# Projections of depth 192: the short second matmuls of two projections side by side on the two halves of the array

## The chip, the cores and the metric

The kernel runs on the 8 cores of one Trainium2 chip. Each core works alone on 8 of the 64 images, with all the weights. The metric is the device time in microseconds of the slowest core. Engines are called as in the profile: PE is TensorE (PEld its weight loads), DVE is VectorE, ACT is ScalarE, POOL is GpSimd, SP issues DMAs.

## What is computed

A small vision tower: patch embedding to rows of 192 numbers, an attention with 12 heads of 64, a quantised gated FFN, a second attention with 12 heads of 16 (rotary), a third attention inside a mixture-of-experts block, and the 8 experts. The parts that the change touches are the projections of a normalised row of 192 numbers:

```python
q = jnp.einsum('bsd,hde->bshe', x, W_Q) + b_Q      # first attention, d = 192, h*e = 768; k and v alike
...
q, k, v = x @ Wq.T, x @ Wk.T, x @ Wv.T             # second attention, 192 -> 192 each
...
qkv = (x @ Wqkv).reshape(B, T, 3, H, HD)           # third attention, 192 -> 3 * 192
```

All three are in float32.

## The kernel before

A core's 8 images of 37 tokens stand as 4 row tiles of 74 rows (R = 74); two tiles form a half of 148 columns (HALF). The array contracts over at most 128 rows, so a projection of depth 192 is two matmuls into the same PSUM place: dimensions 0 to 127, and then 128 to 191.

`turn_rows` (L535) transposes a tile of normalised rows `y`, which DVE's `ln_apply` (L1147) or `affine` (L1157, L1162) writes, into PSUM, and ACT copies it to `xf` (L860). For the second matmul it transposes columns 64 to 191 of `y`, so that rows 64 to 127 of `xf[:, 1]` hold dimensions 128 to 191 and rows 0 to 63 hold dimensions 64 to 127 again. The weights w1 and w3 have dimensions 128 to 191 in rows 64 to 127 of their second half; rows 0 to 63 are zeroed by POOL (L377, L378), and the second matmul runs over all 128 rows. In the trace w1 and w3 are both called `w`.

`by_columns` (L545 the first matmul, L546 the second) gives 128 output columns of a projection for a half: stationary operand 128 x 128 of weights, 148 columns moving. `by_rows` (L549, L550) has the tile's 74 columns of `xf` stationary and 384 or 192 columns of weights moving. One float32 matmul of the program is two MATMUL instructions in the trace.

- `queries_keys0(half)`: 4 groups of 3 `by_columns` with w1, keys and queries of the first attention in turn; `values0(i)`: 2 `by_rows` of width 384 for a tile.
- `projections1(half)`: 3 `project` calls of 3 `by_columns` (keys, swapped keys, queries), then 2 `by_rows` of width 192 (values). DVE multiplies keys and swapped keys by the rotary tables (L1316), each as soon as it is there, POOL adds them (L450), then DVE makes `Qz` from the queries (3 operations, L1324). `scores1` (L731) waits for `Qz`, keys and values.
- `projections2(half)`: queries, keys, values in that order. ACT makes `Qz` (4 operations, L1049) once the queries are there, then copies keys (L1054) and values (L1021). `scores2` (L752, L755) waits for all three.

The order of work is written out by hand per engine (`ORDER`), and each engine goes through its list strictly. On PE it is in part "... qk0.1 scores0.01 turn0.0 qk0.3 ... down.01 turn3.0 hturn.2 turn3.1 hturn.3 proj1.1 down.23 scores1.01 turn3.23 proj1.3 scores1.2 ... turn5.01 proj2.1 turn5.23 scores2.0 proj2.3 scores2.12 ...". `values0` of tiles 0, 1 and 2, 3 runs within scores0 of tile 1 and ahead of scores0 of tile 2.

`scores0(i)` (L592, L596) has 12 float32 matmuls over 64 rows only, which alternate between rows 0 to 63 and rows 64 to 127 of the array and between two PSUM banks. `shares(e)` (L822) has matmuls over 8 rows between the experts' matmuls over 128 rows (L796, L805 to L810).

Of the kernel before, what the change touches and what calls it, by code (L numbers as in the profile page):

```python
# [107 lines left out]
def build_program(nc, t):  # L108
    ctx = ExitStack()
    with ctx:  # L110
# [172 lines left out]
        C = signals("const", "fill zeros posb masks identb bo1")  # L283
# [18 lines left out]
        A1 = signals("attn1", "q k ksw qz ks kt v vo ones s own0 own gel wt pt pv o ot oto op res")  # L302
        A2 = signals("attn2", "q k qz kt v vo s less exp turn pt pv o ot oto op res")
# [10 lines left out]
        def cols(i):  # L314
            return slice(i * R, (i + 1) * R)
# [203 lines left out]
        def _(pe):  # L519
# [10 lines left out]
            def turn_rows(L, i):  # L530

                pe.wait_ge(*after(L, "y", i))
                for c in range(2):
                    a = c * (K0 if L == L6 else K1)
                    tr = nc.tensor.transpose(ps[:, 2 * i, c * R:(c + 1) * R], y[:, i, a:a + 128], ident[0:R, 0:R])  # L535
                tr.then_inc(COLS[i // 2]["tr"], 1)
# [7 lines left out]
            def by_columns(bank, a, w, c, at):  # L544
                nc.tensor.matmul(ps[:, bank, a:a + HALF], w[:, 0, c:c + 128], xf[:, 0, at], start=True, stop=False)  # L545
                return nc.tensor.matmul(ps[:, bank, a:a + HALF], w[:, 1, c:c + 128], xf[:, 1, at], start=False, stop=True)  # L546

            def by_rows(bank, a, w, c, width, i):
                nc.tensor.matmul(ps[0:R, bank, a:a + width], xf[:, 0, cols(i)], w[:, 0, c:c + width], start=True, stop=False)  # L549
                return nc.tensor.matmul(ps[0:R, bank, a:a + width], xf[:, 1, cols(i)], w[:, 1, c:c + width],  # L550
                                        start=False, stop=True)


            def queries_keys0(half):

                pe.wait_ge(*after(L1, "xt", 2 * half + 1))
                if half == 0:
                    pe.wait_ge(C["zeros"], 2)
                else:
# [10 lines left out]
            def values0(i):  # L570
# [7 lines left out]
                for b in range(2):  # L578
                    mm = by_rows(4 + 2 * (i % 2) + b, 0, w1, 4 * VH + b * VH, VH, i)
# [101 lines left out]
            def project(bank, c, half):  # L681
                for m in range(3):
                    mm = by_columns(4 * half + bank, m * HALF, w3, c + 128 * m, half_cols(half))
                return mm

            def values(bank, c, half):
                for s in range(2):
                    mm = by_rows(4 * half + bank, s * D, w3, c, D, 2 * half + s)
                return mm
# [24 lines left out]
            def projections1(half):  # L714
# [139 lines left out]
        def _(act):  # L854
# [190 lines left out]
            def keys_values2(half):  # L1045
# [7 lines left out]
                act.wait_ge(A2["k"], half + 1)  # L1053
                nc.scalar.copy(KT1[:, :, half_cols(half)], ps[:, 4 * half + 1, 0:3 * HALF].rearrange("p (c r) -> p c r", c=3)  # L1054
                               ).then_inc(A2["kt"], 1)
                values_out(A2, 2, half)
# [72 lines left out]
        def _(dve):  # L1129
# [15 lines left out]
            def ln_apply(L, src, dst, i):  # L1145
                dve.wait_ge(*after(L, "rstd", i))
                nc.vector.tensor_scalar(dst[:, i, 0:D], src[:, i, :], mv[:, i, 0:1], rstd[:, i:i + 1], ALU.subtract, ALU.mult  # L1147
                                        ).then_inc(LN[i]["y"], 1)

            def affine(L, i):  # L1150
# [4 lines left out]
                parts = ((0, D, 0),) if L == L5 else ((0, D, 0), (K0, D, D))  # L1155
# [152 lines left out]
            def queries_keys1(half):  # L1308
# [5 lines left out]
                for part, (dst, there) in enumerate(((kc, "k"), (ks, "ksw"))):  # L1314
                    dve.wait_ge(A1[there], half + 1)
# [210 lines left out]
def lay_out(i):  # L1526
# [12 lines left out]
    a["w1"] = k2(np.concatenate([k[:, 0:VH], q[:, 0:VH], k[:, VH:], q[:, VH:], v], axis=1))  # L1539
# [22 lines left out]
    a["w3"] = k2(np.concatenate([heads(q, swapped(q)), heads(k, k), heads(swapped(k), swapped(k)), v,  # L1562
# [28 lines left out]
```

## Time and profile before

| | us |
|---|---|
| median of 3 runs (lowest, highest) | 285.76 (284.48, 286.26) |
| span of the profiled execution (slowest core, core 6) | 286.2 |
| spans of the other cores | 272.2 to 283.8 |
| PE busy on core 6 | 246.5 (86%) |
| DVE, ACT, POOL busy on core 6 | 173.4, 128.4, 119.6 |

PE, DVE, ACT and POOL busy times are of instructions, which overlap on PE: a matmul's record is longer than the distance to the next one. The distance between starts is what a matmul costs in a row of matmuls. The trace also holds the clock granted to TensorE as a share of full speed: 1.00 (2.4 GHz), 0.50 (1.2 GHz), and on some cores 0.81.

### The profile page before, as it was taken

To read this page: it belongs to the slowest core of one execution; us is meant where nothing else is said; L and a number is where in the kernel's file an instruction comes from. 1 tells how busy PE (TensorE), PEld (TensorE's weight loads), DVE (VectorE), ACT (ScalarE), POOL (GpSimd) and SP (SyncE) were. 2 spreads that over 40 slices of the span, in tenths; PEclk is the share of its full clock that TensorE was granted. 3 is DMA by queue.
4 is the path that set the end of the run, shared out by engine and by line. 5 is a ranking of instruction groups with operands and counts; after the bars stand their busy time and mean duration, and the time that the engine had idled before them with its cause. 6 is when DMAs were issued, how large, how long until landed. Compare 5 with 4: busy or idle time off the path is not lost.

```text
span 286.2 us, 4577 instructions; the slowest of 8 cores (272.2 to 286.2 us)
## 1 busy us (share of the span) xinstructions
PE 246.5 (86%) x1688; PEld 215.1 (75%) x1688; DVE 173.4 (61%) x385; ACT 128.4 (45%) x283; POOL 119.6 (42%) x162
## 2 busy tenths in 40 slices
PE   3907899999994499968788999996797999999994
PEld 3807759669961288847677899994797999999994
DVE  0035150149579826789978128248736899999574
ACT  1000327744158522812102468421476778876552
POOL 8206023050268603392126005414269698887000
PEclk9975988888888558886555788657587999999999
DMA  7995998000000000006000000240003425500001
GB/s 179 240 266 185 201 221 330 1 0 2 3 2 0 0 2 0 0 0 196 0 0 0 2 0 2 64 131 1 1 2 136 150 101 192 184 12 1 2 0 32
DMA packets 6753, 20.34 MB, mean 71 GB/s; under 512 B 1396, under 2 KB 3124, under 8 KB 6412
## 3 DMA queue, kind: packets, MB, share of 16 engines
q1 hardware_dynamic: 5916, 18.63, 21.6%
q0 software_dynamic: 384, 0.84, 1.3%
q10 hardware_dynamic: 432, 0.59, 0.8%
q8 instruction: 13, 0.21, 0.3%
q14 instruction: 8, 0.07, 0.1%
HBM read 19.83 MB, written 0.23 MB: 70 GB/s over the span
## 4 chain that ended last, share of the span: by engine, by line
PE 73%; DVE 13%; DMA 6%; issue 3%; ACT 2%; POOL 2%; SPq 1%; DVEq 0%; POOLq 0%; ACTq 0%
PE ps L796 12%; PE ps L545 7%; PE ps L546 7%; DMA mask_in<-in_masks_dram 6%; PE ps L694 6%; PE ps L549 3%; PE ps L550 3%; PE ps L805 3%; PE ps L615 3%; PE ps L626 3%; PE ps L755 3%; PE ps L642 3%; PE ps L709 3%; DVE Pt L1348 2%; PE ps L807 2%
## 5 line engine op out<-in xcount | busy, mean ns | idle before, releaser
L1461 DVE TENSOR_TENSOR gl<-graw,gh 128x296 fp32r<-128x296 f32 x48 | 40.0, 833 | 9.5 <-ACT gh L1102 8.9
L466 POOL TENSOR_TENSOR e1l<-est,e1h 128x768 fp32r<-128x768 f32 x16 | 30.2, 1907 | 25.0 <-ACT e1h L999 25.0
L796 PE MATMUL ps<-xT,e1h 128*128 128x296 f32 x144 | 36.2, 316 | 0.0
L545 PE MATMUL ps<-xf,w 128*128 128x148 f32 x108 | 29.5, 364 | 1.5 <-ACT xf L860 1.4
L796 PE MATMUL ps<-xT,e1l 128*128 128x296 f32 x96 | 28.8, 311 | 0.0
L1096 ACT ACTIVATE graw<-ps 128x296 f32<-128x296 f32 x48 | 20.1, 418 | 18.9 <-PE ps L796 18.7
L546 PE MATMUL ps<-xf,w 128*128 128x148 f32 x108 | 28.5, 354 | 0.0
L796 PEld LDWEIGHTS ps<-xT,e1h 128*128 128x128 f32 x144 | 26.5, 203 | 0.2 <-issue 0.2
L386 POOL TENSOR_TENSOR vare<-mv,eps_ln 74x1 f32<-74x1 f32 x24 | 4.9, 203 | 50.4 <-DVE mv L1143 50.2
L694 PEld LDWEIGHTS ps<-V,Pt 74*74 74x74 f32 x192 | 21.2, 213 | 5.4 <-issue 3.2
L545 PEld LDWEIGHTS ps<-xf,w 128*128 128x128 f32 x108 | 22.8, 251 | 2.5 <-ACT xf L860 2.3
L694 PE MATMUL ps<-V,Pt 74*74 74x17 f32 x192 | 21.1, 261 | 3.7 <-DVE Pt L1348 3.7
L1192 DVE TENSOR_REDUCE peak<-ps 74x12 f32<-74x888 f32 x8 | 8.6, 1076 | 24.0 <-PE ps L755 12.8
L1454 DVE TENSOR_TENSOR graw<-graw,ps 128x296 f32<-128x296 f32 x48 | 21.6, 452 | 2.5 <-PE ps L822 2.4
L546 PEld LDWEIGHTS ps<-xf,w 128*128 128x128 f32 x108 | 22.9, 250 | 0.0
L1102 ACT CAST gh<-graw 128x296 fp32r<-128x296 f32 x48 | 20.9, 435 | 3.1 <-DVE graw L1454 2.2
L535 PE MATMUL ps<-ident,y 74*128 74x74 f32 x32 | 6.1, 304 | 16.1 <-DVE y L1147 11.7
L796 PEld LDWEIGHTS ps<-xT,e1l 128*128 128x128 f32 x96 | 19.3, 201 | 0.0
L535 PEld LDWEIGHTS ps<-ident,y 74*128 74x128 f32 x32 | 4.4, 184 | 18.3 <-issue 8.3
L472 POOL TENSOR_TENSOR e<-est,e 128x384 fp32r<-128x384 f32 x16 | 17.6, 1100 | 0.0
L805 PE MATMUL ps<-gh,e 128*128 128x296 f32 x48 | 15.6, 326 | 1.5 <-DVE gl L1461 1.5
L807 PE MATMUL ps<-gl,e 128*128 128x296 f32 x48 | 14.7, 306 | 0.0
(197 smaller groups left out, 591.7 us busy)
## 6 DMA issues: line engine op xcount, KB each, us to landing
est<-in_moe_dram SPq DMA_DIRECT2D x8, 768.0 KB, 5.1
est<-in_moe_dram SPq DMA_DIRECT2D x8, 576.0 KB, 6.4
w<-in_w_dram SPq DMA_DIRECT2D x1, 1152.0 KB, 12.7
win_in<-in_win_dram SPq DMA_DIRECT2D x1, 1024.0 KB, 7.9
w<-in_w_dram SPq DMA_DIRECT2D x5, 192.0 KB, 4.6
xp<-in_x_dram SPq DMA_DIRECT2D x3, 296.0 KB, 6.3
wtok<-in_wtok_dram ACTq DMA_DIRECT2D x3, 192.0 KB, 5.0
wo<-in_wo_dram SPq DMA_DIRECT2D x1, 576.0 KB, 14.1
```

The costliest lines, as they stand in the source:

```text
L466: nc.gpsimd.tensor_tensor(e1l[:, c, :], raw, e1h[:, c, :].bitcast(F32), ALU.subtract).then_inc(W["el"], 1)
L472: nc.gpsimd.tensor_tensor(e2[:, k, D + K1:2 * D], raw[:, :, 0:K0], e2[:, k, 0:K0].bitcast(F32), ALU.subtract).then_inc(W["el"], 1)
L545: nc.tensor.matmul(ps[:, bank, a:a + HALF], w[:, 0, c:c + 128], xf[:, 0, at], start=True, stop=False)
L546: return nc.tensor.matmul(ps[:, bank, a:a + HALF], w[:, 1, c:c + 128], xf[:, 1, at], start=False, stop=True)
L694: mm = nc.tensor.matmul(ps[0:R, 2 * i, n * (HE + 1):(n + 1) * (HE + 1)], Pt1[:, i, n * R:(n + 1) * R], V1[:, i, n, :], start=True, stop=True)
L796: mm = nc.tensor.matmul(ps[:, j % 4, 0:N], wt, xT[:, k, :], start=(n == 0), stop=(n == 4))
L805: nc.tensor.matmul(ps[:, 4, 0:N], w2[:, k, 0:K0], high, start=first, stop=False)
L807: nc.tensor.matmul(ps[:, 4, 0:N], w2[:, k, 0:K0], low, start=False, stop=last)
L1096: nc.scalar.activation(graw[:, j % RING, :], ps[:, j % 4, 0:N], ACT.Gelu).then_inc(X["gelu"], 1)
L1102: nc.scalar.copy(gh[:, j % 3, :], graw[:, j % RING, :]).then_inc(X["gh"], 1)
L1454: nc.vector.tensor_tensor(graw[:, j % RING, :], graw[:, j % RING, :], ps[:, 6 + j // FM % 2, 0:N], ALU.mult).then_inc(X["gate"], 1)
L1461: nc.vector.tensor_tensor(gl[:, j % 3, :], graw[:, j % RING, :], gh[:, j % 3, :].bitcast(F32), ALU.subtract).then_inc(X["gl"], 1)
```

## The change

The weights w1 and w3 hold dimensions 128 to 191 in both halves of their second part, and so does `xf`: DVE writes columns 128 to 191 of `y` a second time, and `turn_rows` takes columns 128 to 255. The second matmul is over 64 rows, and those of two projections stand on rows 0 to 63 and rows 64 to 127. The order of matmuls is: first matmul of A, first of B, second of A on rows 0 to 63, second of B on rows 64 to 127. Keys and queries of the first attention are taken in twos, keys and swapped keys of the second, queries and keys of the third; values take two column ranges or two tiles. In `projections1` the queries' three second matmuls and the values' two alternate, after all their first ones, and the queries' last is the last of all. Signals that came apart come together. POOL's two memsets go; the DMAs of the second parts carry 128 rows instead of 64.

```diff
-                sp.dma_start(w1[K1:128, 1, part], t["w1"][K1:128, 1, part]).then_inc(w1_in[c], 16)
+                sp.dma_start(w1[:, 1, part], t["w1"][:, 1, part]).then_inc(w1_in[c], 16)
...
-            sp.dma_start(w3[K1:128, 1, :], t["w3"][K1:128, 1, :]).then_inc(IN["w3"], 16)
+            sp.dma_start(w3[:, 1, :], t["w3"][:, 1, :]).then_inc(IN["w3"], 16)
...
-            nc.gpsimd.memset(w1[0:K1, 1, :], 0.0).then_inc(C["zeros"], 1)
-            nc.gpsimd.memset(w3[0:K1, 1, :], 0.0).then_inc(C["zeros"], 1)
...
-                    tr = nc.tensor.transpose(ps[:, 2 * i, c * R:(c + 1) * R], y[:, i, a:a + 128], ident[0:R, 0:R])
+                    tr = nc.tensor.transpose(ps[:, 2 * i, c * R:(c + 1) * R], y[:, i, c * K0:(c + 1) * K0], ident[0:R, 0:R])
...
+            def upper(bank, a, w, c, at, first):
+                return nc.tensor.matmul(ps[:, bank, a:a + HALF], w[:, 0, c:c + 128], xf[:, 0, at], start=first, stop=False)
+
+            def lower(group, bank, a, w, c, at, last):
+                rows = slice(K1 * group, K1 * group + K1)
+                return nc.tensor.matmul(ps[:, bank, a:a + HALF], w[rows, 1, c:c + 128], xf[rows, 1, at], start=False, stop=last)
+
+            def two_by_columns(places, w, first, last, at):
+                for bank, a, c in places:
+                    upper(bank, a, w, c, at, first)
+                for g, (bank, a, c) in enumerate(places):
+                    mm = lower(g, bank, a, w, c, at, last)
+                return mm
...
-                for n in range(4):
+                for n in (0, 2):
                     pe.wait_ge(w1_in[n], 32)
+                    pe.wait_ge(w1_in[n + 1], 32)
                     for m in range(3):
-                        mm = by_columns(4 * half + n, m * HALF, w1, n * VH + m * 128, half_cols(half))
-                    mm.then_inc(A0["qk"], 1)
+                        places = [(4 * half + n + g, m * HALF, n * VH + g * VH + m * 128) for g in range(2)]
+                        mm = two_by_columns(places, w1, m == 0, m == 2, half_cols(half))
+                    mm.then_inc(A0["qk"], 2)
...
-                for b in range(2):
-                    mm = by_rows(4 + 2 * (i % 2) + b, 0, w1, 4 * VH + b * VH, VH, i)
+                mm = two_by_rows([(4 + 2 * (i % 2) + b, 4 * VH + b * VH) for b in range(2)], w1, VH, i)
...
-                project(1, KK3, half).then_inc(A1["k"], 1)
-                project(2, KS3, half).then_inc(A1["ksw"], 1)
-                project(0, Q3, half).then_inc(A1["q"], 1)
-                values(3, V3, half).then_inc(A1["v"], 1)
+                project_two((1, 2), (KK3, KS3), half).then_inc(A1["k"], 1)
+                at = half_cols(half)
+                for m in range(3):
+                    upper(4 * half, m * HALF, w3, Q3 + 128 * m, at, m == 0)
+                for s in range(2):
+                    nc.tensor.matmul(ps[0:R, 4 * half + 3, s * D:s * D + D], xf[:, 0, cols(2 * half + s)], w3[:, 0, V3:V3 + D],
+                                     start=(s == 0), stop=False)
+                lower(0, 4 * half, 0, w3, Q3, at, False)
+                nc.tensor.matmul(ps[0:R, 4 * half + 3, 0:D], xf[K1:128, 1, cols(2 * half)], w3[K1:128, 1, V3:V3 + D],
+                                 start=False, stop=False)
+                lower(0, 4 * half, HALF, w3, Q3 + 128, at, False)
+                nc.tensor.matmul(ps[0:R, 4 * half + 3, D:2 * D], xf[K1:128, 1, cols(2 * half + 1)], w3[K1:128, 1, V3:V3 + D],
+                                 start=False, stop=True).then_inc(A1["v"], 1)
+                lower(0, 4 * half, 2 * HALF, w3, Q3 + 256, at, True).then_inc(A1["q"], 1)
...
-                project(0, Q4, half).then_inc(A2["q"], 1)
-                project(1, K4, half).then_inc(A2["k"], 1)
-                values(2, V4, half).then_inc(A2["v"], 1)
+                project_two((0, 1), (Q4, K4), half).then_inc(A2["q"], 1)
+                for s in range(2):
+                    row_upper(4 * half + 2 + s, w3, V4, D, 2 * half + s)
+                for s in range(2):
+                    mm = row_lower(s, 4 * half + 2 + s, w3, V4, D, 2 * half + s)
+                mm.then_inc(A2["v"], 1)
...
+                if L in (L1, L3):
+                    nc.vector.tensor_scalar(dst[:, i, D:2 * K0], src[:, i, K0:D], mv[:, i, 0:1], rstd[:, i:i + 1],
+                                            ALU.subtract, ALU.mult)
...
-                parts = ((0, D, 0),) if L == L5 else ((0, D, 0), (K0, D, D))
+                parts = ((0, D, 0), (K0, D, D))
```

## Rows read from the trace of the kernel before

**Rows 1.** The spans and clocks of the cores, the fastest and the slowest.
```profile
core 0: 272.2 us, clock 0.873
core 6: 286.2 us, clock 0.793
```

**Rows 2.** The page: chain that ended last by engine; granted clock and DMA rate in 40 slices.
```profile
PE 73%; DVE 13%; DMA 6%; issue 3%; ACT 2%; POOL 2%; SPq 1%; DVEq 0%; POOLq 0%; ACTq 0%
...
PEclk9975988888888558886555788657587999999999
...
GB/s 179 240 266 185 201 221 330 1 0 2 3 2 0 0 2 0 0 0 196 0 0 0 2 0 2 64 131 1 1 2 136 150 101 192 184 12 1 2 0 32
```

**Rows 3.** Chain in order of time (start, length, what), core 6: two MATMULs of values0.
```profile
57.34 0.79 PE ps L550 x2
```

**Rows 4.** Timeline of PE, core 6 (start, length, count): projections at granted clock 0.81.
```profile
121.24 0.48 PE L546 MATMUL ps<-xf,w 128*128 128x148 f32 x2
121.54 0.48 PE L545 MATMUL ps<-xf,w 128*128 128x148 f32 x2
...
122.75 0.57 PE L549 MATMUL ps<-w,xf 128*74 128x192 f32 x2
123.15 0.57 PE L550 MATMUL ps<-w,xf 128*74 128x192 f32 x2
```

**Rows 5.** Timeline of PE, core 6: scores0, matmuls over 64 rows.
```profile
33.65 0.69 PE L592 MATMUL ps<-key_cols,query_rows 71*74 71x444 f32 x2 [0.77 <-ACT QT L886]
34.27 1.18 PE L596 MATMUL ps<-KT,QT 64*74 64x74 f32 x24
35.38 0.69 PE L592 MATMUL ps<-key_cols,query_rows 71*74 71x444 f32 x2
```

**Rows 6.** The same timeline, asked for 34.2 to 34.3 us alone.
```profile
33.95 0.40 PE L592 MATMUL ps<-key_cols,query_rows 71*74 71x444 f32 x1
34.27 0.31 PE L596 MATMUL ps<-KT,QT 64*74 64x74 f32 x2
```

**Rows 7.** Timeline of PE, core 6, clock 1.00: shares between the experts' matmuls.
```profile
221.69 0.30 PE L796 MATMUL ps<-xT,e1h 128*128 128x296 f32 x1
221.83 0.30 PE L796 MATMUL ps<-xT,e1l 128*128 128x296 f32 x1
222.06 0.53 PE L822 MATMUL ps<-weT,select 8*128 8x296 f32 x2
...
222.76 0.30 PE L806 MATMUL ps<-gh,e 128*128 128x296 f32 x1
```

**Rows 8.** Timeline of PE, core 6: first matmuls after a pause, clock 0.50.
```profile
153.43 0.86 PE L545 MATMUL ps<-xf,w 128*128 128x148 f32 x2 [0.37 <-ACT xf L860]
154.08 0.70 PE L546 MATMUL ps<-xf,w 128*128 128x148 f32 x2
```

**Rows 9.** Timelines of DVE and PE, core 6: queries of the second attention and scores1.
```profile
109.92 2.14 DVE L1324 TENSOR_TENSOR Qz<-ps,rope_q 128x592 f32<-128x592 f32 x3 [1.20 <-PE ps L546]
122.97 2.14 DVE L1324 TENSOR_TENSOR Qz<-ps,rope_q 128x592 f32<-128x592 f32 x3 [1.20 <-PE ps L546]
...
112.17 3.85 PE L731 MATMUL ps<-Qz,KT 128*74 128x296 f32 x16
```

**Rows 10.** Timelines of ACT and PE, core 6: first half of projections2 and scores2.
```profile
156.79 2.20 ACT L1049 ACTIVATE Qz<-ps,quarter 128x444 f32<-128x444 f32 x4 [3.42 <-PE ps L546]
...
161.59 0.43 PE L752 MATMUL ps<-key_cols,query_rows 71*74 71x444 f32 x1 [0.41 <-ACT V L1021]
```

**Rows 11.** Timeline of DVE, core 6: ln_apply of 192 columns and the operation after it.
```profile
100.16 0.37 DVE L1147 TENSOR_SCALAR y<-h,mv,rstd 74x192 f32<-74x192 f32 x1
100.44 0.49 DVE L1297 TENSOR_SCALAR q<-t 74x512 bf16<-74x512 f32 x1
```

**Rows 12.** Timelines of POOL and PE, core 6: a removed memset, the first projection.
```profile
4.52 2.04 POOL L377 MEMSET w<- 64x2304 f32 x1
...
23.96 0.86 PE L545 MATMUL ps<-xf,w 128*128 128x148 f32 x2 [0.37 <-ACT xf L860]
```

More of the change, by code:

```diff
@@ L282, in build_program @@
         e_in = [sem(f"in_e{e}") for e in range(2)]
-        C = signals("const", "fill zeros posb masks identb bo1")
+        C = signals("const", "fill posb masks identb bo1")
         W = signals("weights", "eh el")
@@ L301, in build_program @@
         F = signals("ffn0", "xn zn ss1 rms1 ds1 t1 q1 tr1 q1T up sg z ss2 rms2 ds2 t2 q2 tr2 q2T down res")
-        A1 = signals("attn1", "q k ksw qz ks kt v vo ones s own0 own gel wt pt pv o ot oto op res")
-        A2 = signals("attn2", "q k qz kt v vo s less exp turn pt pv o ot oto op res")
+        A1 = signals("attn1", "q k qz ks kt v vo ones s own0 own gel wt pt pv o ot oto op res")
+        A2 = signals("attn2", "q qz kt v vo s less exp turn pt pv o ot oto op res")
         RT = signals("router", "lo rh rl select hx hxt resB logits raw k2 ex we weT weTh weTl")
@@ L533, in turn_rows @@
                 for c in range(2):
-                    a = c * (K0 if L == L6 else K1)
-                    tr = nc.tensor.transpose(ps[:, 2 * i, c * R:(c + 1) * R], y[:, i, a:a + 128], ident[0:R, 0:R])
+                    tr = nc.tensor.transpose(ps[:, 2 * i, c * R:(c + 1) * R], y[:, i, c * K0:(c + 1) * K0], ident[0:R, 0:R])
                 tr.then_inc(COLS[i // 2]["tr"], 1)
@@ L540, in _ @@
                 turn_rows(L1, i)
[L544 to L550, printed above, removed]
-                                        start=False, stop=True)
+            def upper(bank, a, w, c, at, first):
+                return nc.tensor.matmul(ps[:, bank, a:a + HALF], w[:, 0, c:c + 128], xf[:, 0, at], start=first, stop=False)
@@ new lines, in row_upper, with row_lower, two_by_rows @@
+            def row_upper(bank, w, c, width, i):
+                return nc.tensor.matmul(ps[0:R, bank, 0:width], xf[:, 0, cols(i)], w[:, 0, c:c + width], start=True, stop=False)
+            def row_lower(group, bank, w, c, width, i):
+                rows = slice(K1 * group, K1 * group + K1)
+                return nc.tensor.matmul(ps[0:R, bank, 0:width], xf[rows, 1, cols(i)], w[rows, 1, c:c + width],
+                                        start=False, stop=True)
+            def two_by_rows(places, w, width, i):
+                for bank, c in places:
+                    row_upper(bank, w, c, width, i)
+                for g, (bank, c) in enumerate(places):
+                    mm = row_lower(g, bank, w, c, width, i)
+                return mm
@@ L554, in queries_keys0 @@
             def queries_keys0(half):
                 pe.wait_ge(*after(L1, "xt", 2 * half + 1))
-                if half == 0:
-                    pe.wait_ge(C["zeros"], 2)
-                else:
+                if half == 1:
                     pe.wait_ge(A0["vo"], 2)
-                for n in range(4):
+                for n in (0, 2):
                     pe.wait_ge(w1_in[n], 32)
+                    pe.wait_ge(w1_in[n + 1], 32)
                     for m in range(3):
-                        mm = by_columns(4 * half + n, m * HALF, w1, n * VH + m * 128, half_cols(half))
-                    mm.then_inc(A0["qk"], 1)
+                        places = [(4 * half + n + g, m * HALF, n * VH + g * VH + m * 128) for g in range(2)]
+                        mm = two_by_columns(places, w1, m == 0, m == 2, half_cols(half))
+                    mm.then_inc(A0["qk"], 2)
@@ L678, in down_tensor, with project_two @@
                 mm.then_inc(F["down"], 1)
-            def project(bank, c, half):
+            def project_two(banks, columns, half):
                 for m in range(3):
[L683 to L688, printed above, removed]
+                    places = [(4 * half + bank, m * HALF, c + 128 * m) for bank, c in zip(banks, columns)]
+                    mm = two_by_columns(places, w3, m == 0, m == 2, half_cols(half))
                 return mm
@@ L1052, in keys_values2 @@
                         scale=quarter[:, n:n + 1]).then_inc(A2["qz"], 1)
-                act.wait_ge(A2["k"], half + 1)
                 nc.scalar.copy(KT1[:, :, half_cols(half)], ps[:, 4 * half + 1, 0:3 * HALF].rearrange("p (c r) -> p c r", c=3)
                                ).then_inc(A2["kt"], 1)
-                values_out(A2, 2, half)
+                act.wait_ge(A2["v"], half + 1)
+                nc.scalar.copy(V1[:, 2 * half:2 * half + 2, :, 0:HE],
+                               ps[0:R, 4 * half + 2:4 * half + 4, 0:D].rearrange("p s (n e) -> p s n e", n=NH)
+                               ).then_inc(A2["vo"], 1)
             def router_ready(i):
@@ L1313, in queries_keys1 @@
                     dve.wait_ge(IN["rope"], 16 * 6)
-                for part, (dst, there) in enumerate(((kc, "k"), (ks, "ksw"))):
-                    dve.wait_ge(A1[there], half + 1)
+                dve.wait_ge(A1["k"], half + 1)
+                for part, dst in enumerate((kc, ks)):
                     op = nc.vector.tensor_tensor(dst[:, :, half_cols(half)].rearrange("p c (s r) -> p c s r", s=2),
@@ L1538, in lay_out @@
     q, k, v = (i[f"L0_attn_W_{c}"].transpose(1, 0, 2).reshape(D, NH * HD) for c in "QKV")
-    a["w1"] = k2(np.concatenate([k[:, 0:VH], q[:, 0:VH], k[:, VH:], q[:, VH:], v], axis=1))
+    a["w1"] = k192(np.concatenate([k[:, 0:VH], q[:, 0:VH], k[:, VH:], q[:, VH:], v], axis=1))
     a["b_qk"] = np.ascontiguousarray(np.concatenate(
@@ L1561, in lay_out @@
     q4, k4, v4 = (i["L1_ffn_Wqkv"][:, c * D:(c + 1) * D] for c in range(3))
-    a["w3"] = k2(np.concatenate([heads(q, swapped(q)), heads(k, k), heads(swapped(k), swapped(k)), v,
+    a["w3"] = k192(np.concatenate([heads(q, swapped(q)), heads(k, k), heads(swapped(k), swapped(k)), v,
                                    heads(q4, None), heads(k4, None), v4], axis=1))
```

## The prediction

> **What bounds the kernel now.** I read the cores' spans first: core 6 sets the time at 286.2 us, and core 0 is 14 us ahead with a higher clock [rows 1]. So the sum is made on core 6, with its clocks. Its span is 0.4 us above the median of the runs, 285.76; I put the changes on the median. The chain that ended last shows what this core waits for: PE carries 73% of it, DVE 13%. The clock line shows 5 for 1.2 GHz and 8 for 0.81: the four stretches with projections lie at both [rows 2]. So a matmul more or less is mostly on the path, and the question is what one costs.
>
> At 1.2 GHz the first two MATMULs over 148 columns after a pause take 0.65 us from start to start; their record is 0.16 longer than the next, an exposed load of weights, so in a row two take 0.49 and one takes T = 0.247 [rows 8]. At 0.81 the starts of two are 0.30 apart, T = 0.151 [rows 4]. The values' MATMULs take 0.197 each at width 192 [rows 4] and 0.394 at width 384 [rows 3], at 0.81.
>
> **Two matmuls side by side.** The kernel already has such matmuls: scores0 alternates 64-row matmuls on the two halves. The query of a tenth of a microsecond shows two of them starting at 34.27 together [rows 6]. All 24 and one change back take 34.27 to 35.38, 1.11 us [rows 5]. 74 columns take 0.076 at this clock (0.151 x 74 / 148): twelve steps are 0.91, 24 steps would be 1.82. So two halves really run at once, and the four MATMULs of two second matmuls should take 2T instead of 4T. Each matmul is two MATMULs of one half in program order; had they kept that order strictly, the first would have started alone.
>
> The same rows show a price. Going back to 128 rows costs at most 1.11 - 0.91 = 0.20 us; some of it is a small offset in each pair, and I take 0.16. Going in: the second L592 starts 0.30 after the first [rows 5, 6], of which 0.06 is the first's exposed load, so it streams for about 0.24 and could be followed at 34.19; the first 64-row pair starts at 34.27 and has an exposed load of its own, 0.06, so 0.14 to 0.16. About 0.10 of each change is the array running empty and 0.06 the load of 74 columns of weights. With 128 columns of weights, shares gives it directly at full clock: from the last L796 at 221.83 to L806 at 222.76 are four MATMULs (that one, L822 twice, one L805) that in a row would take 0.135 to 0.14 each (221.69 to 221.83), 0.54; they take 0.93, so 0.195 for each of two changes [rows 7]. An exposed load of 128 float32 columns is 0.16 at 1.2 GHz (0.86 against 0.70) [rows 8]; by the clock that is 0.10 at 0.81, and I take 0.11. I call the price of one change of row count S and take S = 0.10 + 0.11 = 0.21 at 0.81, 0.16 for the values (74 stationary columns), and 0.29 at 1.2 GHz (the 0.10 scaled half way to the lower clock, plus 0.16). Its bounds are 0.16, as if 128 columns cost as 74 do, and 0.32.
>
> The Trainium skill (TensorEngine Tiling (Array Packing), Key Properties) says that changing the tiling mode, not just the tile, drains the engine; the trace agrees, with the 0.15 to 0.20 above. The page names a speedup of up to 2x for depth up to 64; with no price on the change, my sum would come out as the first rival below.
>
> **The change part by part.** One unit is first A, first B, second A, second B: 8T before, 4T + S + 2T + S after. It saves 2T and costs 2S.
>
> - Keys and queries of the first attention, first half: 6 units, five at 1.2 GHz: 5 x (0.58 - 0.49) + (0.42 - 0.30) = +0.6. The DVE copy ahead (below) +0.1. Sum +0.7. Second half, 6 units at 0.81: 6 x 0.12 = +0.7.
> - values0, four tiles: 2 x 0.394 - 2 x 0.16 = 0.47 saved each, -1.9.
> - projections1, first half. Keys and swapped keys: two units at 1.2 GHz, one at 0.81, +0.3. Queries before: 12 T = 1.81. Now they end the stage: 6 T first, 4 x 0.197 of values' first, S, then 6 T second, beside which the values' 4 x 0.197 run: 0.91 + 0.79 + 0.21 + 0.91 = 2.8, so +1.0. DVE makes Qz only from the ready queries, and scores1 starts at 112.17 right behind it (109.92 + 2.14) [rows 9]. With +0.3 from DVE ahead, scores1 starts 1.6 later. PE itself is ready earlier and idles. Second half: 3 x 0.12 + 1.0 + 0.15 = +1.5; Qz at 122.97 waits for the queries likewise [rows 9], and behind it in DVE's list stand the ratios and reciprocals that carry the chain to 143. The joint signal for keys costs nothing in the first half: two operations of 0.6 are done before the queries are.
> - projections2, first half. Two more operations of 64 columns for each of two tiles ahead of it, +0.6. Before, ACT starts Qz 3.4 after the first matmul (153.43 to 156.79), beside the keys' matmuls, and scores2 starts at 161.59 behind its copy of the values [rows 8, 10]. Now queries and keys come together after 18T + 5S = 5.9, and 0.5 for the start and the last result, so ACT starts at 154.0 + 6.4 = 160.4 and needs 2.1 + 0.5 + 0.5 = 3.1: scores2 at 163.5, +1.9 with the 0.6. Second half: 3 x 0.12, and the values 2 x 0.197 less, 2 x 0.16 more, together +0.3; ACT's late end lies beside scores2 of tile 1, 2.3 us.
> - DVE's copy: a 192-column TENSOR_SCALAR lets the next operation start 0.28 later [rows 11]; 64 columns lie between 0.1 and 0.28, I take 0.15 for these and 0.15 to 0.2 for the affine ones. In the first attention and at y3.0, y3.1, y3.3 they are on the path.
> - The two memsets (2.04 us each, from 4.52) are over long before PE's first projection at 23.96, which waits for xf from ACT [rows 12]. Nothing is gained. The DMAs carry 1.18 MB more (64 x 2 x 2304 x 4 bytes); PE does not wait for weights at 23.96, and w3 is used at 102. Cost 0; were PE to wait for it, the first four parts of w1 (0.4 MB of it) would cost 2 us at some 200 GB/s [rows 2].
>
> Sum: 0.7 - 1.9 + 0.7 + 1.6 + 1.5 + 1.9 + 0.3 = +4.8. 285.8 + 4.8 = 290.6 us.
>
> **The rivals.**
>
> *Changes are free, faster.* If the array went from 128 to 64 rows with no pause here (S = 0), each of some 60 changes would give its 0.2 to 0.3 back, 13.4 in all: 285.8 + 4.8 - 13.4 = 277.2. For it: two halves do run at once. Against: both kinds of change in the trace pay, in every one of them that I looked at. It decides once the mean S is below two thirds of mine, 0.14. Chance 0.12.
>
> *Changes are cheap, same.* If S is 0.16 everywhere, the lower bound, 60 changes give back 4 us: about 286.5. Chance 0.12.
>
> *Strictly in order.* If the second MATMUL of A keeps those of B from passing it, a pair takes 3T. One T more in each unit, 0.39 in each values0, 0.2 in each mixed part: +6.8, 297.4. Against it is the common start at 34.27 [rows 6]. The Trainium skill (TensorE: Matmul & The Clock Gate, Part 3) has the MATMULs start and end strictly in program order; by that rule this rival would hold. The two starts together at the head of the group do not bear it out. Chance 0.08.
>
> *The clock.* PE now idles ahead of scores1 and scores2. If 10 us of PE's work at 0.81 ran at 1.2 GHz, that is 10 x (0.81 / 0.50 - 1) = +6: 297. Chance 0.08. Or core 6 is granted full clock as core 0 is; then the next slowest core, 283.8 in span, sets the time: 288 to 289. Chance 0.06.
>
> **How the numbers follow.** Forecast 290.6, chance 0.54. The range of 282 to 297 takes in the cheap changes and leaves out the free ones (0.12) and most of strict order. A measurement can tell about 1% here, so same is 282.9 to 288.6: cheap changes, the better clock and the low edge of the forecast, 0.2. Faster 0.14, slower 0.66.
>
> **What would show it.** In the new trace: the four second MATMULs of a unit start in two pairs T apart; between the last first one and the first pair there is T + 0.2 or more, and again on the way back; a unit of keys and queries in the second half takes 1.33 us instead of 1.21. values0 takes 2.7 us a tile instead of 3.15. DVE's Qz starts 1 us or more later after the first projection matmul; ACT's Qz in projections2 starts 6.4 after it instead of 3.4. Wrong would be no gap between first and second matmuls, or single starts T apart.

## The result, and the profile after

The changed kernel took 294.89 us, median of 4 runs (290.72 to 298.46); the kernel before, on the same chip, 285.12 (284.25 to 286.26). With disturbed runs left out the ratio is 1.0252, 95% interval 1.0185 to 1.032. The profiled execution took 290.7 us, and all eight cores ended within 4.4 us of each other; before, core 0 was 14 us ahead [rows 1]. The two profiled executions are the longest of the four of before (286.26) and the shortest of the four after (290.72), so they show less of the difference than the medians do.

The cores of the changed kernel, fastest and slowest:

```profile
core 0: 284.3 us, clock 0.814
core 7: 288.7 us, clock 0.817
```

The page of the changed kernel (PE's busy share and granted clock in 40 slices of 7.2 us, then the chain that ended last, by engine):

```profile
PE   0927999989993488868898999999498999999994
...
PEclk9985557999999557995755579955669999999999
...
PE 61%; DVE 17%; ACT 8%; DMA 6%; issue 5%; POOL 2%; SPq 1%; DVEq 0%; POOLq 0%
```

Two things have moved. ACT and "issue" carry 13% of the chain instead of 5% [rows 2], and the clock line has a longer low stretch at the start: 5557, on this core 1.2 GHz from 20 to 47 us, where the line of before has 75, from 19 to 29 us on core 6. PE's busy digits there are 7, then 9: the clock is low while the engine works, not because it stands still.

The chain of waits of the changed kernel, core 7 (start, length, what), at the first projections (clock 0.50), at the second half of the first attention (clock 1.00), and at its third tile:

```profile
24.37 1.35 PE ps L541 x4
25.73 0.80 PE ps L545 x4
26.52 1.28 PE ps L541 x4
27.81 0.80 PE ps L545 x4
...
50.63 1.90 ACT wq_in L894 x2
52.53 0.83 ACT wq_out L894 x2
53.37 6.10 issue
59.46 0.41 POOL wall L414
...
60.42 2.09 ACT win_in L900
62.51 0.92 ACT wout_in L900
63.43 0.69 ACT V L920
64.12 0.14 issue
64.25 0.60 PE ps L607 x2
...
121.81 0.70 PE ps L541 x4
122.51 0.45 PE ps L545 x4
```

L541 is a first matmul over 128 rows, L545 a second one over 64, L607 the start of `scores0`. A unit (two projections, one group of 128 columns) is 1.28 + 0.80 = 2.08 us at 1.2 GHz and 0.70 + 0.45 = 1.15 at full clock. The rows of 50.63 to 64.25 are work that PE waits for: ACT sums the absolute weights of the next layer, POOL adds them over the partitions (the 6.10 of "issue" and `wall`), ACT scales the weights, and only then copies the values out of the banks that `scores0` of tile 2 needs.

PE's timeline, asked for stretches around the second matmuls:

```profile
25.66 0.62 PE L545 MATMUL ps<-xf,w 64*128 64x148 f32 x2
...
26.07 0.46 PE L545 MATMUL ps<-xf,w 64*128 64x148 f32 x2
```

Two start at 25.66 and two at 26.07. The last first matmul starts at 25.27 (the same timeline), so the first pair comes 0.39 after it where a next matmul in a row would come after T = 0.247, and its record is 0.16 longer than the second pair's: an exposed load, as the working had it.

The two pairs start 0.41 apart, which is T and this load; in a row of units the load shows once in each direction.

The timelines of DVE and ACT, for the queries of the second and third attention (before: [rows 9, 10]):

```profile
113.79 2.14 DVE L1353 TENSOR_TENSOR Qz<-ps,rope_q 128x592 f32<-128x592 f32 x3 [2.27 <-PE ps L545]
...
163.74 2.20 ACT L1073 ACTIVATE Qz<-ps,quarter 128x444 f32<-128x444 f32 x4 [6.41 <-PE ps L545]
```

DVE's Qz starts 9.9 after the first projection matmul (103.92) instead of 7.8; ACT's starts 6.4 after its own (157.38) instead of 3.4.

### The profile page after: what moved, and what is told of

Read it like the earlier page. It is cut to its first block, busy times and chain, and to the rows that moved or that the text cites. A ratio compares the mean times of both kernels' runs of the same rounds, so it can differ in the third digit from the quotient of the medians.

```text
span 288.7 us, 4593 instructions; the slowest of 8 cores (284.3 to 288.7 us)
## 1 busy us (share of the span) xinstructions
PE 244.9 (85%) x1688; PEld 201.1 (70%) x1688; DVE 176.8 (61%) x401; ACT 127.6 (44%) x283; POOL 115.8 (40%) x160
## 4 chain that ended last, share of the span: by engine, by line
PE 61%; DVE 17%; ACT 8%; DMA 6%; issue 5%; POOL 2%; SPq 1%; DVEq 0%; POOLq 0%
PE ps L820 12%; PE ps L541 8%; DMA mask_in<-in_masks_dram 6%; PE ps L705 5%; PE ps L545 5%; PE ps L829 3%; PE ps L831 2%; DVE Pt L1377 2%; PE ps L830 2%; PE ps L833 2%; PE ps L834 2%; PE ps L641 2%; PE ps L657 2%; PE ps L611 2%; PE ps L720 1%
## 5 line engine op out<-in xcount | busy, mean ns | idle before, releaser
L1490 DVE TENSOR_TENSOR gl<-graw,gh 128x296 fp32r<-128x296 f32 x48 | 40.9, 851 | 6.9 <-ACT gh L1128 5.9
L541 PE MATMUL ps<-xf,w 128*128 128x148 f32 x108 | 28.3, 402 | 1.3 <-ACT xf L884 1.1
L541 PEld LDWEIGHTS ps<-xf,w 128*128 128x128 f32 x108 | 20.8, 256 | 6.6 <-issue 4.6
L531 PE MATMUL ps<-ident,y 74*128 74x74 f32 x32 | 6.7, 322 | 15.7 <-DVE y L1176 11.0
L545 PE MATMUL ps<-xf,w 64*128 64x148 f32 x108 | 18.7, 420 | 0.0
L1212 DVE TENSOR_TENSOR KT<-ps,bqk 128x444 f32<-128x444 f32 x4 | 2.5, 620 | 21.1 <-PE ps L545 21.1
L545 PEld LDWEIGHTS ps<-xf,w 64*128 64x128 f32 x108 | 11.3, 240 | 5.8 <-issue 5.8
```

What stands on the lines that cost most here:

```text
L541: return nc.tensor.matmul(ps[:, bank, a:a + HALF], w[:, 0, c:c + 128], xf[:, 0, at], start=first, stop=False)
L545: return nc.tensor.matmul(ps[:, bank, a:a + HALF], w[rows, 1, c:c + 128], xf[rows, 1, at], start=False, stop=last)
L1490: nc.vector.tensor_tensor(gl[:, j % 3, :], graw[:, j % RING, :], gh[:, j % 3, :].bitcast(F32), ALU.subtract).then_inc(X["gl"], 1)
```

## The experiments

They came in three batches. In every batch the kernel before ran beside the others (285.12, 283.61, 284.69 and 285.78 us, the first with the changed kernel). Beside the changed kernel its four runs took 284 to 286 us; of the 30 runs in the three batches seven took 275 to 276 and the others 282 to 293. Against those seven even the changed kernel's two shortest runs (290.7 and 292.1) are some 16 us slower, not 10. Two theories stood at first. **Price**: each change of row count costs S, later queries and keys cost their waits, and that is all. **Clock**: these small stops also keep TensorE at 1.2 GHz, and what PE saves or loses shifts where its clock falls.

```text
kernel                     time us, median (range)   span of a core, median   us at 1.2 GHz *
before                     285.12 (284.3 to 286.3)   272.8                     77
after                      294.89 (290.7 to 298.5)   288.0                     102
copies_only                287.64 (287.2 to 292.4)   283.8                     77
values_only                288.65 (286.0 to 294.4)   283.3                     94
full_rows                  289.44 (287.7 to 300.8)   285.4                     90
grouped                    290.38 (289.0 to 299.5)   286.4                     89
first_only                 284.46 (283.3 to 285.7)   279.6                     92
later_only                 299.71 (295.5 to 301.7)   291.1                     92
before_values_first        275.72 (274.2 to 276.6)   271.9                     78
copies_values_first        281.03 (277.8 to 287.1)   274.7                     72
values_only_values_first   285.38 (281.5 to 286.1)   276.4                     78
grouped_values_first       283.47 (282.8 to 284.6)   280.1                     92
full_rows_values_first     289.12 (281.8 to 294.6)   280.2                     75
after_values_first         291.07 (290.6 to 295.3)   286.8                     106
* of a core, until 225 us, median of the 8 cores of the profiled run, summed from the clock steps
```

The kernel's time is that of its slowest core, and one core with a late fall of the clock sets it. So the column of core spans (all cores of all runs) says more about what an edit costs. For before it is 272.8 over its 30 runs in these batches, so a typical core loses 15.2 us by the whole change. The last column does not count time at 0.81.

**The copies alone, and the new order alone.** copies_only is the kernel before with weights and columns in both halves; every second matmul stays over 128 rows.

```diff
-                    a = c * (K0 if L == L6 else K1)
+                    a = c * K0
+                if L in (L1, L3):
+                    nc.vector.tensor_scalar(dst[:, i, D:2 * K0], src[:, i, K0:D], mv[:, i, 0:1], rstd[:, i:i + 1],
+                                            ALU.subtract, ALU.mult)
-                parts = ((0, D, 0),) if L == L5 else ((0, D, 0), (K0, D, D))
+                parts = ((0, D, 0), (K0, D, D))
```

> The kernel before with only what lies around the matmuls: DVE writes columns 128 to 191 of y twice, the transpose takes columns 128 to 255, the second parts of w1 and w3 come by DMA over 128 rows (the upper 64 of them zeros), the memsets are gone. The matmuls and their order are those of before. My theory (DVE's extra operations 0.1 + 0.3 + 0.15 + 0.6 us on the path, DMA and memsets nothing): +1.2 us, 286.3. A rival (the larger DMAs hold up something that I took for covered): 2 us or more, with a later first projection or a later scores0 of tile 2. In both, TensorE's clock rises at 28 to 30 us as before.

full_rows is the changed kernel with its second matmuls over 128 rows (the other half's weights are zeros), so it has the new order but no new change of row count.

```diff
-                return nc.tensor.matmul(ps[:, bank, a:a + HALF], w[rows, 1, c:c + 128], xf[rows, 1, at], start=False, stop=last)
+                return nc.tensor.matmul(ps[:, bank, a:a + HALF], w[:, 1, c:c + 128], xf[:, 1, at], start=False, stop=last)
```

> The changed kernel in everything but the number of rows: the second matmuls run over all 128 rows, with zero weights in rows 0 to 63, in the new order and with the new joint signals. It has no change of row count in the projections and nothing side by side. Theory of the changes' price (S = 0.2 to 0.3 us each, about what the side by side saves): about as slow as the changed kernel, 290 to 292, of which 1.2 are DVE's copies and some 4.5 the later queries (scores1 1.5 later in each half, scores2 1.3). Rival, the clock: in the changed kernel the clock rises at 42 to 47 us, before at 28 to 30. If the stops at the changes hold the clock down, it rises at 28 to 30 here, and scores0 of tile 0 starts at 34 instead of 37 to 38. If the joint order held it down, it rises late here too.

Measured: 287.64 and 289.44. In both the clock rises from 1.2 GHz at 26 to 30 us, as before; in the changed kernel it does so at 42 to 47 on all eight cores. So neither the copies nor the order keeps it down. But four cores of copies_only (two more are at 0.81) and five of full_rows fall back to 1.2 GHz at 57 to 60 us, all but one of them for 17 to 24 us, and this hid what the copies themselves cost.

**Fewer changes of row count, and the values alone.** grouped is the changed kernel with all six first matmuls of a pair of projections ahead of all six second ones: one change each way in place of three, 32 fewer in all. values_only is copies_only with `values0` on halves.

```diff
+            def three_by_two(rounds, w, at):
+                for m, places in enumerate(rounds):
+                    for bank, a, c in places:
+                        upper(bank, a, w, c, at, m == 0)
+                for m, places in enumerate(rounds):
+                    for g, (bank, a, c) in enumerate(places):
+                        mm = lower(g, bank, a, w, c, at, m == 2)
```

> The changed kernel with fewer changes of row count: for each pair of projections all six first matmuls, then all six second ones on the two halves, so 2 changes per pair of projections instead of 6. 32 changes fewer in all. Theory of the changes' price: 32 times 0.2 to 0.3, 8 us on PE, of which some 6 on the path: 4 to 7 us below the changed kernel. If stops also hold the clock down, it rises earlier than 42 us, and another 2 to 4 us come back in the first stage. Rival (the changes are cheap and the later queries are the cause): within 1.5 us of the changed kernel.

> copies_only with one part of the change: the values of the first attention, four tiles, with their second matmuls on the two halves (384 columns each, so each change of row count is paid by a longer matmul). My theory: PE saves 0.47 us in each tile, so up to 1.9 us against copies_only. Rival: from the values of tile 1 on, ACT's sums of absolute weights, POOL's sum over partitions and ACT's scaling (about 14 us from the copy of the values to scores0 of tile 2) set the time where the clock is full, so only the first two tiles gain, 0.9 us or less.

Measured: 290.38 and 288.65. grouped is 4.5 us below the changed kernel, as expected; values_only gains nothing on copies_only. In grouped the clock rises at 27 to 30 us: it is the many stops of the units that hold it down, not 64-row matmuls as such. `values0` of tile 2 starts at 48.2 us instead of 56.7 (median of the cores), but `scores0` of tile 2 at 58.0 instead of 62.0: the weight scaling of ACT and POOL bounds it, half of what PE had gained goes into waiting, and then the clock falls at 55 to 59 on all eight cores. The gain up to there is lost after it.

**The wait taken away.** In ACT's list the scaling of the weights (`weight0.1`) is swapped with the copies of the values for tiles 2 and 3 (`scores0.2`), in the kernel before and in grouped.

```diff
-qk0_out.3 turn0_out.01 weight0.1 scores0.2 exp0.23
+qk0_out.3 turn0_out.01 scores0.2 weight0.1 exp0.23
```

> The kernel before with one swap in ACT's list: the copies of the values of tiles 2 and 3 stand ahead of the scaling of the FFN weights, where they stood behind it. So scores0 of tile 2 no longer waits for POOL's sum over partitions and ACT's 3 us of scaling. Theory of the idle wait (in the traces so far a core whose PE idles between 50 and 60 us is granted 1.2 GHz for 17 to 24 us from 55 to 60 us on, and reaches the second attention 8 to 11 us later): scores0 of tile 2 starts 0.5 to 2 us earlier, fewer cores take that fall than with the kernel before, and the time goes down towards 275, the lowest run of before. Rival (the fall has nothing to do with the wait): as many cores with the fall, and less than 1 us gained.

> The grouped kernel (all six first matmuls of a pair of projections, then all six second ones on two halves) with the same swap in ACT's list. In the grouped kernel PE reached the values of tile 2 at 48 us but scores0 of tile 2 only at 58, and 7 of 8 cores fell to 1.2 GHz at 55 to 58. Theory of the idle wait: scores0 of tile 2 starts at 53 to 55 us, the fall goes on most cores, and the time is 5 us or more below the grouped kernel, 280 to 285. Rival (what costs is in the projections of the later stages): 1 us or less.

The chain of before on core 1, and of before_values_first on core 0, ahead of `scores0` of tile 2:

```profile
45.15 6.73 issue
51.87 0.41 POOL wall L417
...
52.83 2.09 ACT win_in L876
54.92 0.92 ACT wout_in L876
55.84 0.69 ACT V L896
56.53 0.14 issue
56.66 0.60 PE ps L592 x2
```

```profile
55.15 0.65 PE ps L550 x2
55.79 0.65 PE ps L549 x2
56.44 0.65 PE ps L550 x2
57.08 0.39 PE ps L592 x2
```

Stretches of the same two cores (window, length, PE busy and its instructions, granted clock, DMA share, GB/s):

```profile
44.00:54.00 10.00, 9.70 (x64) 1.00 0.24 96
54.00:60.00 6.00, 4.55 (x54) 0.90 0.00 0
60.00:80.00 20.00, 20.00 (x162) 0.60 0.01 2
```

```profile
54.00:60.00 6.00, 6.00 (x64) 1.00 0.00 0
60.00:80.00 20.00, 18.98 (x200) 1.00 0.01 3
```

Core 1 of before stands still for 1.45 us at 55, falls to 0.60 in the mean and does 162 matmuls in 20 us; with the swap PE has no such pause, the clock stays at 1.00, and it does 200. A pause does not always bring the fall. Core 5 of before waits longer and keeps 1.00 until 84 us (PE's timeline, with the idle time and what ended it in brackets):

```profile
57.83 0.60 PE L592 MATMUL ps<-key_cols,query_rows 71*74 71x444 f32 x2 [1.74 <-ACT V L896]
```

In the 64 cores of the eight profiled executions without the swap, all 27 that wait 1.8 us or more ahead of `scores0` of tile 2 fall to 1.2 GHz at 55 to 60 us; of the 15 that wait 1.3 to 1.7 us seven do; of the 22 others, with 1.1 us or less, none does.

Every core of before_values_first ended at 274.6 us or earlier in ten runs, and the kernel took 275.72 where before took 284.69 beside it. Four of before's 14 runs there took 275 to 276 us as well, and against those the swap gains nothing (ratio 1.0018, interval 0.9986 to 1.0051). So it makes no run faster than the best of before; it takes away the runs at 283 to 286 us, and with them 9 us (3%) of the median. It is the fastest kernel of this study. grouped gained 6.9 us from the same swap, but stays 8 us above before_values_first, and all its eight cores still fall, now at 61 to 64 us.

**Which half of the change.** first_only has the change in the first attention alone, later_only in the second and third alone; both have all the copies.

> The change in the first attention alone (keys, queries and values with w1 on two halves, 6 matmuls' places as in the changed kernel), and the second and third attention with their matmuls of before over 128 rows. DVE's copies and the larger DMAs are in. Theory of the changes' price with the clock: the clock rises at 42 to 47 us as in the changed kernel, scores0 of tile 2 starts at 62; from the first projections of the second attention on it runs as copies_only, so it is 3 to 5 us faster than the changed kernel in every core's span. Rival (the later stages hold the clock or the late queries cost nothing): as slow as the changed kernel.

> The other part alone: projections of the second and third attention as in the changed kernel, keys, queries and values of the first attention as before. The clock rises at 28 to 30 us, scores0 of tile 2 starts at 57 to 58 as in copies_only. In the second attention scores1 starts 1.5 us later after its first projection than in copies_only, in both halves, and scores2 1.3 us. By the first theory the undisturbed cores stand some 4 to 5 us above those of copies_only (276 to 279), 281 to 284. Rival (the price lies only in the first attention): 276 to 279.

Measured: 284.46 and 299.71. first_only rises from 1.2 GHz at 41 to 46 us like the whole change, so the units of the first attention do this by themselves; its cores do not fall at 57. later_only rises at 26 to 30, six of its cores fall at 57 to 60 (three of them for 17 to 20 us), and from the second attention on it pays the most: 12.4 to 13.3 us from `projections1` to `scores1` against 8.5 to 9.6 in copies_only. The clock does there what it did in the first attention: it is back from 1.2 GHz 3 to 6 us after the first matmul of `projections1` in copies_only and full_rows, and 9 to 11 us after it in later_only.

The two parts don't add up in the kernel's median: the first costs it nothing (284.46 against 284.69 beside it), the later ones 15.0, and both together 9.8 in their own batch. By the span of a core the first costs 6.8 us (279.6 against 272.8) and the later ones 18.3. The slow first stage spares the cores the fall at 57, which makes up for it in the slowest core, but not against the runs of before that have no such fall.

**All parts with the wait taken away.** The same swap in copies_only, values_only, full_rows and the changed kernel.

> The kernel before with ACT's value copies ahead of its scaling of the weights, and of the change only the vector engine's copies of 64 columns and the wider weight transfers (weights and columns in both halves, every matmul over 128 rows). It takes the falls of the clock after 57 us away from the copies' price. Theory 'the copies cost more than I put in': the undisturbed cores of copies_only ended 4 to 5 us behind those of the kernel before, so this ends 4 to 5 us behind before_values_first: 280, every core between 274 and 279. Rival 'the copies cost my 1.2 us, and the rest of copies_only was clock': 277, and no core above 276.

> copies_values_first, and besides the second matmuls of the first attention's values, tile by tile, on the upper and lower 64 rows. Theory 'the price S holds and PE sets the time here': 0.4 us less for each of four tiles, so scores0 of tile 2 starts 1.6 to 1.9 us earlier than in copies_values_first and the time is 1.5 to 2 us lower. Rival 'PE's saving ends in its wait for ACT and POOL, which prepare the next weights': values0 of tile 2 starts about 1 us earlier, scores0 of tile 2 not more than 0.3 us earlier, and the time is the same within 0.5 us.

> The changed kernel in its new order of matmuls, with every second matmul over all 128 rows (zeros in the other half's weights), and ACT's value copies ahead of its scaling of the weights. Against copies_values_first it has the later queries and keys alone, and no change of row count beside those the kernel before has. Theory 'the order costs what I gave it': projections1 without the prices of the changes +0.8 a half and projections2 +1.6, together some 3 us: 283 if copies_values_first is at 280. The clock rises from 1.2 GHz at 26 to 30 us. Rival 'the order costs nothing, the prices of the changes are all of it': within 1 us of copies_values_first.

> The changed kernel with ACT's value copies ahead of its scaling of the weights, nothing else. Theory 'the changes of row count hold the clock at 1.2 GHz to 42 us or later': scores0 of tile 2 starts 5 us later than in full_rows_values_first, minus some 2 us for what values0 saves, and the time is 3 to 5 us above full_rows_values_first: 286 to 288. The swap gives the kernel less than it gives the kernel before (9 us on the median there), since its cores do not fall at 57 us anyway: 291 to 292 without, so 4 to 6 us. Rival 'the price of the changes is all': a clock that rises at 26 to 30 us and 1 us above full_rows_values_first, 284.

By the median span of a core, the steps from before_values_first are 271.9, copies 274.7 (+2.8), new order 280.2 (+5.5), halves 286.8 (+6.6): together +14.9, of which the kernel's time shows +15.3 (275.72 to 291.07). The times between are uneven (281.03 and 289.12, where 280 and 283 were expected): in single cores of these kernels the clock falls or sits at 0.81, and part of the +5.5 is of this kind. The copies cost less than I had expected by then (2.8, not 4 to 5). The values alone cost 1.7 instead of gaining 1.9: `scores0` of tile 2 starts 1.25 us earlier (54.06 instead of 55.31, median of the cores), and then six of eight cores fall at 64 to 67 us for 3 to 7 us, which copies_values_first does not. For after_values_first I expected 4 to 6 us below the changed kernel and 3 to 5 above full_rows_values_first; it is 3.8 below and 2.0 above.

The last step, 128 against 64 rows in the same order of instructions, core 0 of full_rows_values_first and of after_values_first (windows as above):

```profile
24.00:44.00 20.00, 19.07 (x142) 0.88 0.90 253
```

```profile
24.00:44.00 20.00, 19.65 (x107) 0.51 0.88 267
```

and a unit at full clock with all 128 rows (the same core of full_rows_values_first):

```profile
44.00 0.50 PE ps L541 x4
44.51 0.50 PE ps L545 x4
...
52.88 1.29 PE ps L555 x4
54.17 1.29 PE ps L559 x4
```

At full clock a unit costs 1.15 - 1.00 = 0.15 us more on halves, and a tile of `values0` 0.34 less (2.58 against 1.44 + 0.80 = 2.24 in after_values_first). For 24 units and 4 tiles that is 3.6 - 1.4 = 2.2 us. But undisturbed cores differ by 12.9 (274.6 and 287.5 for core 2), since PE is busy 19 to 20 of the 20 us from 24 to 44 in both and does 107 matmuls in place of 142: a clock of 0.51 in place of 0.88. Core 0 starts its first projection at 23.5 us in both and needs 31.5 and 37.5 us from there to `scores0` of tile 2. Of these 6.0 us the price of the changes at full clock is 0.4 (12 units less 4 tiles of values). Another 5.6 us of its 13.0 come behind the start of `scores2` (118.1 and 123.7 us), where the two kernels differ only in the second half of `projections2`. Up to 225 us a core spends 106 us at 1.2 GHz in place of 75. The larger part of what the halves cost is clock.

## Why the prediction was right, and which steps failed

The sign was right and the time is in the range of 282 to 297: 290.6 predicted, 290.7 in the profiled execution, 294.89 median. The change itself was forecast as +4.8; the medians differ by 9.8, the span of a typical core by 15.2. That the sum comes so near is luck in two ways: errors of its parts cancelled, and it was made on a core that already had a bad clock. The stretches of the two profiled executions, in us:

```text
from, to                              core 6, core 7 after    median of the cores     forecast
start, first projection               24.0   24.4   +0.4      24.4   23.8   -0.5
first projection, scores0 of tile 2   35.2   39.9   +4.7      32.9   38.5   +5.5      -0.5
scores0 of tile 2, projections1       43.0   39.7   -3.3      43.0   39.7   -3.3       0
projections1, scores1                 10.0   12.1   +2.1       9.4   12.9   +3.5      +1.6
scores1 of tile 0, of tile 2          13.0   12.9   -0.1      12.1   12.9   +0.8      +1.5
scores1 of tile 2, projections2       28.3   28.5   +0.2      28.5   28.7   +0.2       0.6 of the 1.9
projections2, scores2                  8.2    9.5   +1.3       7.7    9.5   +1.8      +1.9 with these
scores2, end                         124.6  121.9   -2.8     121.2  120.4   -0.8      +0.3
together                             286.2  288.7   +2.5     282.0  287.1   +5.1      +4.8
```


- **Pairs side by side: right.** The four MATMULs of two second matmuls start in two pairs, 25.66 and 26.07. The trace does not name the half of a record; but the two passes of one matmul need the same rows, so each pair must be one pass of A and one of B. The Trainium skill (TensorE: Matmul & The Clock Gate, Part 3) has MATMULs start strictly in program order; here the first pass of B's second matmul starts with the first pass of A's, ahead of A's other pass, so for matmuls on different halves the measurement decides against it, and the rival "strictly in order" falls.
- **The price S: right.** 2.08 for a unit at 1.2 GHz gives S = (2.08 - 6 x 0.247) / 2 = 0.30 (I had 0.29). At full clock, where T is 0.125 (1.00 us for the 8T of full_rows_values_first), it is (1.15 - 6 x 0.125) / 2 = 0.20. A tile of `values0` is 8 MATMULs in 2.58 us over 128 rows; six of them would be 1.94, and it takes 2.24 on halves, so S = 0.15 (0.16). The rivals of free and of cheap changes fall with it.
- **Queries later: right in mechanism, near in size on the slowest core.** ACT's Qz starts 6.4 us after the first matmul as forecast, `scores2` 1.3 us later (9.48 after it instead of 8.16; 1.3 forecast without the copies ahead), `scores1` 2.1 later (1.6). On the median core `scores1` is 3.5 later, because there too the clock comes back later.
- **The first attention: failed.** I put +0.7 - 1.9 + 0.7 = -0.5 us for it; it took +4.7. The unit's cost was right, but the clock of the stage was taken from before: 1.2 GHz for five of the first six units, 0.81 then. The stops kept it at 1.2 GHz until 42 to 47 us. My rival of a worse clock looked for the idle time ahead of `scores1` and `scores2`, not for the stage in which the changes lie closest.
- **values0 on the path: failed.** The -1.9 was put on the path, but behind tiles 0 and 1 PE waits for ACT and POOL on this chain: grouped is 8.5 us ahead of the changed kernel at `values0` of tile 2 and 4 at `scores0` of tile 2.
- **Between 60 and 102 us: not foreseen.** I put nothing here, and it took -3.3: after, the clock stays full until 86 us or later, before it is 0.81 on core 6, and cores 1, 2 and 4 fall to 1.2 GHz at 59. This gave back most of what the first stage lost.
- **The core I made the sum on.** Core 6 was at 0.81 in three of the stages, the changed kernel showed 0.81 in none, so the second half of `projections1` (+1.5 forecast, -0.1 measured) and the part behind `scores2` (+0.3 forecast, -2.8 measured) got their cost back from the clock. No term of the sum stood for this.
- **The copies: mis-sized.** 1.2 forecast, 2.8 by the median span of a core; the fastest cores of copies_values_first and before_values_first end together (269.8 and 269.9).

## What to carry to other kernels

Two 64-row matmuls do run at once, but each change of row count is a stop: with 128 weight columns of float32 it costs about 1.6 T at full clock (0.20 us against 0.125), so a pair that saves 2T must not pay two changes; put many short matmuls behind one change. Where TensorE carries the chain, price an edit by the clock that it leaves behind as well as by its own time: look at the granted clock of each stage on every core, and don't hold it fixed. Before shortening what an engine does, look whether its next wait is for somebody else; here one swap in ACT's list, which removed a wait of some 1.5 us, took 9 us off the median by sparing cores a fall of the clock. And look at the best runs and the spans of all cores before you call such a gain a faster kernel: against the best runs of before it was none.

## What the runs showed of the hardware

- The row count's changes keep the granted clock low in a dense stretch: 0.51 from 24 to 44 us with PE busy 19.65 of 20, against 0.88 with PE busy 19.07 and 128 rows in the same order. With a third of the changes (grouped) it rises at 27 to 30 us again.
- A stage that saves PE time can be paid back by the clock of the next: values_only_values_first and grouped_values_first reach `scores0` of tile 2 at 54.1 and 52.1 us, earlier than copies_values_first with 55.3, and then need 45.7 and 48.8 to `projections1` where that needs 40.4, with falls to 1.2 GHz that start at 61 to 67 us. Ahead of each of these falls PE waits for POOL. Core 0 of values_only_values_first, PE's timeline and the chain that ended last:

```profile
65.65 3.27 PE L637 MATMUL ps<-V,Pt 74*74 74x65 f32 x24 [3.23 <-POOL V L402]
...
60.84 0.99 POOL h L410
61.83 3.69 POOL V L402
```

  POOL's operation on `V` of tile 2 takes 3.3 to 3.8 us on the six cores that fall, and 1.68 on every core of copies_values_first:

```profile
60.95 1.68 POOL L402 TENSOR_TENSOR V<-V,bv_t 74x768 f32<-74x768 f32 x1
```

  On this core of copies_values_first (core 0) it is over at 62.63, before DVE starts to scale the weights (`win_in`, 62.99). On core 0 of values_only_values_first DVE starts that at 62.30, in the middle of it. The eight cores of grouped_values_first wait 3.2 to 5.7 us for POOL from 59 to 61 us on. The one core of full_rows_values_first that falls at 66 us, though it had saved nothing, has the same wait (3.22 us from 64.1). No core of these kernels at full clock without the wait falls there. That DVE beside it makes POOL's operation longer is read from these records; no run takes it away. Why single cores sit at 0.81 stays open.
